# Tile assignment cut up between attention's batches, and one more shared unit ahead of the expert tiles

## The diff under test

- The assignment is cut into pieces. `count_tiles` and `ended_regions` stay between shared units 0 and 1. `owners` comes behind the first scores, `ended_tiles`, `begins` and `starts` come in attention's batches 0 and 1. Attention on TensorE waits for `r_counted` (the counts have been read from their bank) and no longer for `r_start` (all is assigned).
- SyncE loads the weights of tiles 0 and 1 ahead of the padding.
- `weights(g)` comes right behind `place(g)` (slots), and ScalarE's `lean_of(2)` one item earlier.
- `AHEAD` is 4 and was 3: three shared units lie ahead of attention, unit 3 in its last two batches, half of unit 4 ahead of the tiles, and half of unit 4 and units 5 to 7 behind them.
- Batch 7's two choices are added by VectorE, no longer by TensorE. The last batch has its halves in two banks, is added in halves and stored in halves.
- `DOWN_FREE` and `SUMMED` (the counts of additions that are waited for) and the order of VectorE's additions behind the tiles follow from that.

```diff
-LEAN_AT = {5: 1, 11: 2, 16: 3, 22: 4}
+LEAN_AT = {5: 1, 16: 3, 22: 4}
-AHEAD = 3
+AHEAD = 4
-LOADS = (2, 3, 0, 4, 1, 5, 7, 6)
-STORES = (2, 3, 4, 0, 5, 1, 6, 7)
+LOADS = (2, 3, 0, 4, 1, 5, 6, 7)
+STORES = (2, 3, 4, 0, 5, 1, 6)
...
             sp.wait_ge(r_start, 1)
+            load_weights(0)
+            load_weights(1)
             for e in range(E):
                 ...
                 sp.dma_start(slot_x[rows, :], pads[e * SLOTS:(e + 1) * SLOTS, :]).then_inc(padded, 16)
-            for j in range(WEIGHT_RING):
+            for j in range(2, WEIGHT_RING):
                 load_weights(j)
...
+            for n in range(2):
+                sp.wait_ge(x_add, HALF_SUMMED[n])
+                sp.dma_start(half(batch(out_tiled, BATCH - 1), n), half(batch(x_all, BATCH - 1), n)).then_inc(stored, 16)
...
+                if m == 10:
+                    lean_of(2)
...
             place(1)
+            weights(1)
             a_low(3)
             values(1)
-            weights(1)
...
             values(2)
             place(2)
+            weights(2)
             a_shifts(4)
             a_normal(6)
             a_normal(7)
             a_low(5)
             values(3)
-            weights(2)
...
                 if b == 0:
-                    assign()
-                elif b == 1:
-                    assign_rows()
+                    count_tiles()
+                    ended_regions()
             scores_diag(0, 6)
+            owners()
             add_shared(AHEAD - 2)
...
                 states_out(b, PAIRS[b % 3][0])
+                if b == 0:
+                    ended_tiles()
+                elif b == 1:
+                    starts()
...
                     scores_diag(b + 2, PAIRS[(b + 2) % 3][0])
+                    if b == 0:
+                        begins()
...
             add_choice(2, 0)
             shared_product(AHEAD, 1)
             add_choice(2, 1)
-            for b in range(AHEAD + 1, BATCH):
-                shared_product(b, 0)
-                shared_product(b, 1)
-                if b < BATCH - 1:
-                    add_choice(b - 1, 0)
-                    add_choice(b - 1, 1)
-                add_shared(b - 1)
-            add_choice(6, 0)
-            add_choice(6, 1)
-            add_shared(7)
+            add_choice(3, 0)
+            shared_product(AHEAD + 1, 0)
+            shared_product(AHEAD + 1, 1)
+            add_choice(3, 1)
+            add_choice(AHEAD, 0)
+            add_choice(AHEAD, 1)
+            add_shared(AHEAD)
+            shared_product(BATCH - 2, 0)
+            shared_product(BATCH - 2, 1)
+            add_choice(BATCH - 3, 0)
+            add_choice(BATCH - 3, 1)
+            add_shared(BATCH - 3)
+            add_choice(BATCH - 2, 0)
+            shared_product(BATCH - 1, 0)
+            add_choice(BATCH - 2, 1)
+            shared_product(BATCH - 1, 1)
+            add_choice(BATCH - 1, 0)
+            add_choice(BATCH - 1, 1)
+            add_shared(BATCH - 2)
+            add_last(0)
+            add_last(1)
...
-                if b == PE_SUM:
-                    pe.wait_ge(y_in[b], 16)
-                    for k in range(TOP):
-                        mm(down_bank(b)[:, :], ident, y_in_sb[b][:, k, :, :].rearrange("p t d -> p (t d)"), start=(k == 0), stop=False)
-                    pe.wait_ge(d_act, CS * (b + 1))
                 for t in range(TPB):
+                    to = last_bank(2 * t // TPB) if b == BATCH - 1 else down_bank(b)
...
+                    if b == BATCH - 1 and t == TPB // 2 - 1:
+                        last.then_inc(d_y, 1)
                 last.then_inc(d_y, 1)
...
-            pe.wait_ge(r_start, 1)
+            pe.wait_ge(r_counted, 2)
             diag(0, 6)
```

More of the change, by code:

```diff
@@ L81 @@
 EARLIER = AHEAD + 2 * BATCH
-SUMMED = {2: EARLIER + 2, 3: EARLIER + 5, 4: EARLIER + 8, 5: EARLIER + 11, 6: EARLIER + 14, 7: EARLIER + 15}
-DOWN_FREE = {5: EARLIER + 5, 6: EARLIER + 8, 7: EARLIER + 11}
+SUMMED = {2: EARLIER + 2, 3: EARLIER + 4, 4: EARLIER + 7, 5: EARLIER + 10, 6: EARLIER + 15}
+HALF_SUMMED = (EARLIER + 16, EARLIER + 17)
+DOWN_FREE = {6: EARLIER + 7, 7: EARLIER + 10}
 POOL_SUMS = (0, 1)
-PE_SUM = 7
-LOADS = (2, 3, 0, 4, 1, 5, 7, 6)
-STORES = (2, 3, 4, 0, 5, 1, 6, 7)
+LOADS = (2, 3, 0, 4, 1, 5, 6, 7)
+STORES = (2, 3, 4, 0, 5, 1, 6)
 C_ID = 0
@@ L229, in block_kernel @@
         b_h, b_gelu, b_o, b_evac, b_v = sems("b_h", "b_gelu", "b_o", "b_evac", "b_v")
-        r_step, r_root, r_cum, r_rank, r_pos, r_slot, r_start, r_gap, r_lean, r_weight = sems(
-            "r_step", "r_root", "r_cum", "r_rank", "r_pos", "r_slot", "r_start", "r_gap", "r_lean", "r_weight")
+        r_step, r_root, r_cum, r_rank, r_counted, r_pos, r_slot, r_start, r_gap, r_lean, r_weight = sems(
+            "r_step", "r_root", "r_cum", "r_rank", "r_counted", "r_pos", "r_slot", "r_start", "r_gap", "r_lean", "r_weight")
         pushed = [sem(f"pushed{g}") for g in range(len(GROUPS))]
@@ L247, in batch, with half @@
             return ap[:, b * TPB:(b + 1) * TPB, :]
+        def half(ap, n):
+            return ap[:, n * TPB // 2:(n + 1) * TPB // 2, :]
         def tiles_of(g):
@@ L270, in down_bank, with last_bank @@
             return bank[3 - max(0, b - AHEAD) % 2]
+        def last_bank(n):
+            return (down_bank(BATCH - 1), bank[1])[n]
         def over_tiles(ap):
@@ L367, in _ @@
                 sp.dma_start(batch(out_tiled, b), batch(x_all, b)).then_inc(stored, 16)
+            for n in range(2):
+                sp.wait_ge(x_add, HALF_SUMMED[n])
+                sp.dma_start(half(batch(out_tiled, BATCH - 1), n), half(batch(x_all, BATCH - 1), n)).then_inc(stored, 16)
             for j in range(EXPERT_TILES - ROW_RING, EXPERT_TILES):
                 sp.wait_ge(e_s[j % ROW_RING], rows_landed(j))
-            sp.wait_ge(stored, 16 * BATCH)
+            sp.wait_ge(stored, 16 * (BATCH + 1))
         @block.gpsimd
@@ L791, in choose, with choose_and_root @@
                 carried(g)
-            def choose_and_root(g, other):
+            def choose_and_root(g, other, between=None):
                 logits_out(g)
@@ L799, in choose_and_root @@
                 best_places(g)
+                if between is not None:
+                    a_low(between)
                 root_square(other)
@@ L829, in over_j, with count_tiles @@
                 return ap.unsqueeze(1).to_broadcast([P, EXPERT_TILES, E])
-            def assign():
+            def count_tiles():
                 counts = bank[6 + LAST % 2][:, EG:EG + E]
@@ L835, in assign @@
                 dve.wait_ge(last_in, 16)
-                step(nc.vector.tensor_tensor(pad_at[:, :], counts, base.rearrange("p (e t) -> p e t", t=GT)[:, :, 0], ALU.add))
-                step(nc.vector.tensor_scalar(cnt_i[:, :], counts, float(SLOTS - 1), None, ALU.add))
+                nc.vector.tensor_tensor(pad_at[:, :], counts, base.rearrange("p (e t) -> p e t", t=GT)[:, :, 0], ALU.add).then_inc(r_counted, 1)
+                nc.vector.tensor_scalar(cnt_i[:, :], counts, float(SLOTS - 1), None, ALU.add).then_inc(r_counted, 1)
+                dve.wait_ge(r_counted, 2)
                 step(nc.vector.tensor_scalar(tiles_i[:, :], cnt_i[:, :], SLOTS.bit_length() - 1, None, ALU.arith_shift_right))
@@ L840, in assign, with ended_regions @@
                 step(nc.vector.tensor_tensor_scan(tile_end[:, :], ones_e[:, :], tiles_f[:, :], 0.0, ALU.mult, ALU.add))
[L841 to L849, removed]
+            def ended_regions():
+                settle()
+                begun(nc.vector.tensor_tensor(je(ended), over_j(tile_end[:, :]), je(tile_no), ALU.is_le))
@@ new lines, in owners, with ended_tiles, begins, starts @@
+            def owners():
+                settle()
+                begun(nc.vector.tensor_reduce(owner_f[:, :], je(ended), AX.X, ALU.add))
+            def ended_tiles():
+                settle()
+                begun(nc.vector.tensor_tensor(je(since), je(ended), over_j(tiles_f[:, :]), ALU.mult))
+            def begins():
+                settle()
+                begun(nc.vector.tensor_reduce(began_f[:, :], je(since), AX.X, ALU.add))
+            def starts():
+                settle()
+                nc.vector.tensor_tensor(began_f[:, :], je(tile_no)[:, :, 0], began_f[:, :], ALU.subtract)
@@ L851, in assign_rows @@
                 step(nc.vector.tensor_scalar(homes_i[:, :], je(tile_no)[:, 0:ROW_RING, 0], tile_end[:, E - 1:E], None, ALU.add))
+                nc.vector.scalar_tensor_tensor(began_f[:, :], owner_f[:, :], float(REGION // SLOTS), began_f[:, :], ALU.mult, ALU.add)
                 step(nc.vector.tensor_scalar(homes_i[:, :], homes_i[:, :], ROW_RING.bit_length() - 1, None, ALU.arith_shift_right))
-                step(nc.vector.tensor_scalar(landed[:, :], homes_i[:, :], float(16 * SUB), None, ALU.mult))
+                nc.vector.tensor_scalar(start_at[:, :], began_f[:, :], float(SLOTS), None, ALU.mult)
@@ L854, in assign_rows @@
```

(29 more changed lines are left out.)

## The program it belongs to

```python
xn = _layernorm(x, axis=-1)
x = x + attn(xn, ...) + ffn(xn, ...)
# attn: q, k, v = gelu(xn @ W1 + b1) @ W2 + b2, causal scores without softmax, then a layer norm
scores = jnp.einsum('bid,bjd->bij', q, k) / scale * tril
out = layernorm(jnp.einsum('bij,bjd->bid', scores, v)) * ln_w + ln_b
# ffn: a shared expert on all tokens, and the two best of 12 experts for each token
ys = _geglu(xf @ Ws1 + bs1) @ Ws2 + bs2          # 128 -> 2*256 -> 128
logits = (xf @ Wr + br) / TAU
top_val, top_idx = jax.lax.top_k(logits, 2)      # weights: softmax of the two
yE = _geglu(xf @ We1[e] + be1[e]) @ We2[e] + be2[e]   # 128 -> 2*384 -> 128
```

## The kernel as it stood

| | |
|---|---|
| median of the timed runs | 300.42 us |
| profiled execution: its own time | 298.63 us |
| profiled execution: span | 296.8 us |
| mean granted TensorE clock | 0.994 |
| busy: TensorE, weight loads, VectorE, ScalarE, GpSimd | 284.9, 266.0, 236.9, 203.1, 167.1 us |
| chain that ended last: TensorE, VectorE | 82%, 13% |

### One profiled run, no edit

How to read it: one execution, slowest core, us unless ns; L and a number is a source line. 1 busy time by engine, 2 the same in 40 slices (tenths; PEclk the granted TensorE clock), 3 DMA queues, 4 the chain that set the end, 5 groups by cost and what they waited for, 6 DMA issues and landing times.

```text
span 296.8 us, 7007 instructions
## 1 busy us (share of the span) xinstructions
PE 284.9 (96%) x2215; PEld 266.0 (90%) x2215; DVE 236.9 (80%) x702; ACT 203.1 (68%) x447; POOL 167.1 (56%) x170
## 2 busy tenths in 40 slices
PE   8899799994999999999999999999999999999995
PEld 8677578674999999999999999999999999998993
DVE  4999974877366759898989898989898989865973
ACT  3697578650123447899999999999999988865230
POOL 3357747777777604587555555555555555566800
PEclk9999999999899999999999999999999999999999
DMA  6924734111558821587777887888777777739642
GB/s 201 304 85 141 208 147 128 54 50 56 164 145 256 322 73 40 193 264 251 263 249 244 238 260 246 268 244 263 242 247 258 258 252 256 248 104 390 241 141 71
DMA packets 40532, 59.85 MB, mean 202 GB/s; under 512 B 5360, under 2 KB 24432, under 8 KB 40272
## 3 DMA queue, kind: packets, MB, share of 16 engines
q1 hardware_dynamic: 35696, 49.44, 53.8%
q0 software_dynamic: 4800, 9.97, 9.4%
HBM read 45.24 MB, written 15.17 MB: 203 GB/s over the span
## 4 chain that ended last, share of the span: by engine, by line
PE 82%; DVE 13%; issue 1%; DMA 1%; ACT 1%; POOL 0%; DVEq 0%; POOLq 0%
PE bank L1333 20%; PE bank L1105 12%; PE bank L1106 12%; PE bank L1107 12%; PE bank L1254 4%; PE bank L1308 3%; PE bank L1263 3%; PE bank L1286 3%; PE bank L1177 2%; DVE stats L645 2%; PE bank L1288 2%; PE bank L1277 2%; PE bank L1180 2%; DVE xT_lo L705 1%; DVE wide L662 1%
## 5 line engine op out<-in xcount | busy, mean ns | idle before, releaser
L404 POOL DMA_INDIRECT result<-h_sb,wide x86 | 85.8, 997 | 66.6 <-ACT h_sb L566 52.3
L1105 PE MATMUL bank<-parts_hi,xT_hi 128*128 128x256 f32 x258 | 83.0, 322 | 0.2 <-DVE parts_lo L1021 0.2
L1333 PE MATMUL bank<-down,wide 128*128 128x128 f32 x516 | 78.4, 275 | 0.0
L398 POOL DMA_INDIRECT slot_x<-wide,slot x64 | 62.9, 984 | 25.2 <-issue 17.7
L560 ACT ACTIVATE gate_sb<-bank,down 128x256 f32<-128x256 f32 x129 | 61.1, 474 | 19.2 <-PE bank L1107 18.5
L1107 PE MATMUL bank<-parts_hi,xT_lo 128*128 128x256 f32 x258 | 72.8, 282 | 0.0
L1106 PE MATMUL bank<-parts_lo,xT_hi 128*128 128x256 f32 x258 | 72.6, 281 | 0.0
L1333 PEld LDWEIGHTS bank<-down,wide 128*128 128x128 f32 x516 | 68.2, 191 | 0.3 <-DVE wide L1027 0.2
L1027 DVE SCALAR_TENSOR_TENSOR wide<-bank,down,gate_sb 128x256 f32<-128x256 f32 x129 | 61.7, 478 | 3.5 <-ACT gate_sb L560 1.8
L1105 PEld LDWEIGHTS bank<-parts_hi,xT_hi 128*128 128x128 f32 x258 | 49.2, 191 | 0.6 <-DVE parts_lo L1021 0.6
L1106 PEld LDWEIGHTS bank<-parts_lo,xT_hi 128*128 128x128 f32 x258 | 49.1, 190 | 0.0
(11 more groups left out here) (133 smaller groups left out, 501.6 us busy)
## 6 DMA issues: line engine op xcount, KB each, us to landing
up<-in_expert SPq DMA_DIRECT2D x43, 384.0 KB, 3.3
down<-in_expert SPq DMA_DIRECT2D x43, 259.0 KB, 4.0
wide<-slot_x SPq DMA_DIRECT2D x43, 132.0 KB, 3.1
kT_all<-result SPq DMA_DIRECT2D x4, 512.0 KB, 5.6
v_all<-result SPq DMA_DIRECT2D x4, 512.0 KB, 10.0
out<-x_all SPq DMA_DIRECT2D x8, 256.0 KB, 2.4
slot_x<-in_pads SPq DMA_DIRECT2D x12, 132.0 KB
x_all<-in_x SPq DMA_DIRECT2D x3, 512.0 KB, 6.4
```

The source lines that it names most:

```text
L398: nc.gpsimd.indirect_dma_start(slot_x, bass.IndirectOffsetOnAxis(ap=slot[:, k, t:t + 1], axis=0), wide[k][:, t, :], None).then_inc(pushed[ ...
L404: nc.gpsimd.indirect_dma_start(result, bass.IndirectOffsetOnAxis(ap=xs_sb[j % ROW_RING][:, s, D:D + 1].bitcast(u32), axis=0), ys_sb[:, j % ...
L1105: mm(dst, w_high, x_high, start=True, stop=False)
L1333: last = mm(bank[u][:, s * D:(s + 1) * D], eact[:, u, c, s * P:(s + 1) * P], e2_sb[j % WEIGHT_RING][:, W_DOWN + c * D:W_DOWN + (c + 1) * D ...
```

## Forecast, written ahead of the run

The prediction took TensorE, busy 96% of the span, as the bound. Its terms -1.0 - 3.6 - 0.3 made -4.9 us, with 0.3 us taken off for VectorE's order: 295.8 us, range 293.8 to 298.8.

## Measured

Slower: a run takes 1.4% more time than it did.

The change made the kernel slower: 303.94 us median of 4 runs (303.29 to 305.36), against 300.3 us for the kernel before (298.6 to 300.7, 4 runs). The ratio is 1.014, with a 95% interval of 1.0101 to 1.0179. The profiled execution took 303.29 us, its span is 301.4 us, 4.6 us longer than before.

A forecast was written before the change was run, and what follows sets the result against it.

The forecast's parts named there:

- the rows should be there when tile 0 is: Ahead of tile 0: GpSimd's scatters end earlier, part of their 6.9 us wait for row weights goes, so rows are in time.
- gaps of VectorE: Between attention's first two batches: the row slots are computed while VectorE is otherwise idle; no cost was put down.
- The way to the other side: Before tile 0: late assignment (some 11 us) delays rows, TensorE stands still 5 us or more, loses clock: 301 us; slower 0.05.
- The gain in front: Ahead of attention: 3.8 us wait and 1.7 us low clock go, a 4.5 us shared unit enters; 1.0 us shorter.
- The gain behind the tiles: Behind the last tile: 6.2 us of TensorE work goes, VectorE becomes the bound and gives back about 2.6, leaving 3.6 us.
- VectorE's order: An allowance of 0.3 us taken off the summed gain for the order of VectorE's work; no place given.
- The gain of the store in halves: At the end of the kernel: storing the last batch in halves gives about 0.3 us.

## Looking back

### Why the prediction was wrong

I forecast 295.8 us (293.8 to 298.8), and the kernel took 303.94 us.

**The main cause of the slower time is that the rows of tile 0 come late, because the assignment ends 13.5 us later and SyncE then has a list of about 24 us (12 paddings and five pairs of weight loads) to issue before the first row load.** With nothing but the pieces of the assignment put back between the shared units, the changed kernel took 295.55 instead of 303.94 us. With the assignment left late and only the weight loads of two tiles issued behind the first row loads instead of ahead of them, it took 297.06 us, and TensorE's wait ahead of tile 0 fell from 5.8 to 0.6 us.

**The step that failed** is that the rows should be there when tile 0 is, put down at no cost. It looked at GpSimd's scatters alone. They did end earlier, by about 3 us, but they stopped being what comes last. I costed neither the issues on SyncE nor the room that they had. Both stood in the trace of the kernel before: 12 paddings in 15.4 us, five pairs of weights in 8.3 us, and then a wait of 7.9 us for the scatters. Whatever starts this list may move by 7.9 us for free and pays for each us beyond: 13.5 - 7.9 = 5.6 us, and the first row load was issued 5.6 us later. In its place the runs showed a wait of 5.8 us on TensorE and about 1.6 us of low clock behind it.

A second term put at nothing is smaller: the pieces of the assignment were to run in gaps of VectorE. They held TensorE up by 0.8 us in attention (31.0 instead of 30.2 us from its first `states` to tile 0), and with the assignment back between the shared units it was 30.2 us again.

The Trainium skill says of this in "Perfetto Trace Analysis", What "DMA-bound" means, that a kernel can be bound on the sequencer that issues its DMAs, and that the window in the profile is then descriptor generation and not data movement. The trace agrees in part. From 86.85 to 111.57 us the list runs through with no wait in it, while the DMA engines are 66% busy. But of these 24.7 us only about 9.8 are the transfers' own issues (12 of 0.53 and 10 of 0.34 us); the rest is register loads and gaps. And data movement counts at the end: the DMA engines are 94% busy from 110 to 115 us, where the first row load takes 4.0 us to land. The remedy that the section names, larger descriptors, was not tried; another order of the list took away most of the wait.

**The way to the other side that I named was the right one, and it was priced well in part.** I wrote that rows which reach tile 0 late make TensorE stand still for 5 us or more and lose its clock, for 301 us, and gave slower 5 chances in 100. The wait was 5.8 us, and the clock behind it, 0.61 over 5 us, cost about 1.6 us; with the 0.8 us in attention that I had not counted the time came to 303.94 us. Subtracting the 7.9 us from the 11 us by which I let the assignment end later would have given rows 3.1 us late, an estimate that makes a wait likely and not one case in twenty. It takes the 13.5 us that were measured to get to the 5 us that I named; my 11 us were too few.

**The gain in front (1.0 us) was right.** From the start of shared unit 0 to attention's first `states` it was 17.3 us before and 16.1 us after, 1.2 us less with a unit more in it, and the clock held at 1.00 where it had been 0.70.

**The gain behind the tiles (3.6 us) was nearly right.** From the first matmul behind the tiles to the end of the last addition it was 23.94 us before and 19.80 us after, 4.1 us less. Of the 6.2 us of TensorE's work that were taken out there, 6.2 - 4.1 = 2.1 us came back. I said 2.6, though the 19 us of VectorE and 17 us of TensorE that I set against each other give 2, and I took off another 0.3 us for VectorE's order. The bound there is VectorE as I said: the last `shared_down` waits 1.24 us for it. The kernel with the assignment put back and one small step of VectorE's (the low part of batch 4) moved had the same 19.80 us.

**The gain of the store in halves (0.3 us) was wrong.** From the end of the last addition to the end of the span it was 2.76 us before and 2.84 us after. Half the bytes (128 instead of 256 KB) saved nothing there. What adding in halves saved ahead of this mark is part of the 4.1 us and wasn't measured by itself.

**With the late rows taken away, the predicted time came out, in part by luck:** 295.55 us with the assignment back, 295.27 us with the small step moved back too, 297.06 us with the assignment late and only SyncE's list in another order. The terms in front and behind the tiles were sound, but errors nearly cancel in the sum: in front and behind the tiles the change gave 1.2 + 4.1 = 5.3 us, 1.0 more than the 4.3 that I forecast (1.0 and 3.6, less 0.3 for VectorE's order); the 0.3 us for the store didn't come, and 0.8 us in attention were left out. And the two kernels that took 295.3 to 295.6 us don't have the assignment where the prediction had it.

**A loss whose cause stays open.** The profile after is 1.7 us late before shared unit 0, with a clock of 0.63 from 36.4 to 41 us behind a wait of 1.8 us, where the profile before shows 1.00 behind a wait of 1.56 us. Putting the low part of batch 4 back moved the wait and shortened it to 1.5 us, and the clock was still 0.63 and the time unchanged (304.25 us). Of seven runs of the kernel before, two took 298.7 and 298.8 us at a mean clock of 0.994, and five took 299.98 to 300.76 us at 0.986 to 0.989. The profile before is of an execution of the first sort. That the other five lose their clock in this same place is likely: 0.007 less of clock over 298 us is about 2 us, an estimate, and the loss here is 1.7. But none of them was profiled; it stays open, and with it why the clock fell in some executions.

### What to carry to other kernels

- Before moving what releases a queue of transfers, add up what the queue must issue before the first transfer that is needed, and read how long it waits further down: that wait is the room of the move. Here it was 7.9 us for a move of 13.5 us, so the rows' first load was 5.6 us late; the trace before, with the move of 11 us that I expected, already said 3.1.
- In a queue that works in order, put first what the next consumer needs first. The weight loads of two tiles issued behind the first row loads were worth 6.9 us, with no instruction of any compute engine moved.
- When a wait on the bounding engine is filled with work, ask what else hung on the same signal. Here TensorE and SyncE waited for the same one, and only one of them could do without it.

### What the runs showed of the hardware

- Issuing a transfer whose address is loaded from memory cost SyncE 1.3 us for a padding of 132 KB (15.4 us for 12), of which the transfer's own issue is 0.53 us and a register load from on-chip memory 0.27 us. A pair of weight loads took 1.65 us. These are times of the queue and not of the data: the median load of `up` landed within 3.4 us.
- The same row load of 132 KB landed in about 2.2 us when it stood behind one pair of weight loads, with the DMA engines 75% busy while it was under way, and in 4.0 us when three pairs had been issued just ahead of it, with the DMA engines 89% busy.
- A wait of 5.8 us on TensorE left a granted clock of 0.61 over the 5 us from 115 us. Of the waits of 1.5 to 1.8 us in the first stage, the one before left it at 1.00 from 36.4 to 41 us, those of four other kernels at 0.63 or 0.64, and that of the kernel with the assignment alone put back at 0.50, the lower of its two levels (1.2 GHz), all through.
